# Gated values split in fp16 and turned by DMA, with the forward transform in fp16, in a long-convolution and gated-MLP layer

## The chip, the cores and the metric

The kernel runs on one core of a Trainium2 chip. The metric is the device time of one execution in microseconds (us); the median of several executions is compared. Profiles are of one execution. Engines: PE (matrix multiplication; PEld are its weight loads), DVE (vector), ACT (scalar and activation), POOL (general SIMD), SP (here the issuer of nearly all DMAs).

## The reference

Eight sequences x of 512 rows and 512 channels pass through an attention-like block and a gated MLP, each with a residual and a normalization behind it:

```python
u = x @ in_proj_w.T + in_proj_b              # 1536 channels
uc = conv(u, short_w) + short_b              # causal, 3 taps, per channel
x0, x1, v = split(uc, 3)                     # 512 channels each
v = v * x1                                   # the gated values
v = irfft(rfft(v, 2L) * rfft(k, 2L))[:L] + v * filter_bias   # k: a filter made by a small sine network
y = v * x0
x = layernorm(x + y @ out_proj_w.T + out_proj_b)
h = silu(x @ Wg.T) * (x @ Wu.T)              # 1408 hidden, W = (wq - 128) * scale
x = layernorm(x + h @ Wd.T)
```

## The kernel before

The work is cut into 16 half sequences n (all 512 rows, 256 channels each, as two chunks c of 128) and, for the MLP, 16 pairs m of row blocks. A program written out as a list of steps in `program()` runs over n = 0 to 19 with eleven beats each; every engine walks the same list in order and runs its own part of each step, waiting on semaphores. Within a beat `beat_steps` puts: the gate and up projection `gu` of one hidden block of an earlier pair (m = n - 4 or n - 3), the readers of what PE produced in the beat before, PE's shared products (`ip`, `iv`, `op`, `tv`, ...), then `silu`, the spectral products `mul` (DVE) and `acc` (POOL), `hmul`, `hhi`, `hlo` and the down projection `dn`. `setup_steps` spreads the preparation of the weights over n = 0 to 2 (`wmax`, `wscale`, `stage`, `spec`, `code`), and two tables, `FILLING` and `EMPTYING`, move single steps behind others, in the first few and the last few halves.

A half goes through these steps. `ip` projects one chunk for one of V, X1, X0 into a PSUM bank; `conv` applies the three taps (ACT, then two DVE instructions, lines 780, 1041, 1044); `v1` (POOL, line 872) multiplies V by X1 in place, so that `cv` holds the gated values with channels on partitions and time along the columns. `tv` (PE, line 1250) turns them: two groups of four 128x128 transpositions into a PSUM bank. `vsplit` takes the high part out of the bank (ACT, line 789) and the rest (DVE, line 1050) into `vT_hi` and `vT_lo`, in reduced float32. `fw` (PE, `three`, lines 1159 to 1161) is the forward transform of one 128-row block j: high times high, high times low, low times high, for real and imaginary part, six matmuls of 256 columns. `mul` (DVE, line 1068) and `acc` (POOL, lines 879 to 886) multiply by the filter's spectrum and add up, `iv` (PE, line 1276) transforms back, `y` (DVE, line 1077) multiplies by X0, `z` splits, `op` projects, `ln1`, `stat`, `var`, `norm` normalize; `resid` (POOL, line 902) adds a bias to the residual rows ahead of `ln1` (line 1083). The input x of later sequences is scaled with `xmax` (line 921) and `xscale` (lines 942 to 950) and split into `xT_hi` and `xT_lo` (lines 756, 1026; the first two sequences, lines 761, 1031). The normalized rows of pairs 1 to 12 are turned by DMA already: `x2part` splits them into fp16 `parts`, and SP issues four DMA transposes per pair (`x2dma`, line 662).

What `fw` waits for, before:

```python
pe.wait_ge(*read_of(use["tv", n, j // 2]))
if k >= 2:
    pe.wait_ge(made_done, made["mul", n - (j < 2), (j + 2) % 4, 3, 1] + 1)
```

`dn` waits for `hlo` of its own hidden block (line 1147), `gu` for the `hmul` two blocks earlier.

## Time and profile before

| | |
|---|---|
| median of 3 executions | 990.19 us (988.64 to 991.0) |
| the profiled execution | 989.24 us |
| its span | 987.4 us |
| PE, DVE busy | 955.4, 762.8 us |
| POOL, ACT busy | 555.6, 437.2 us |
| TensorE clock granted, mean | 0.995 |

The span runs from the first to the last instruction of the program; the execution's own time is 1.84 us longer. Busy time is the time in which an engine has at least one instruction under way; matmuls are pipelined, so that the duration of one (273 ns for 256 columns) is more than the distance to the next, and the cost of one is read from start to start. An idle time is shown in brackets with what ended it.

### The profile page before, as it was taken

The page shows a single profiled execution, that of the slowest core. Times are in us where ns is not written, and L with a number is a line of the kernel's source. Part 1 is how long each engine was busy: PE and PEld are TensorE (multiplying, and loading weights), DVE is VectorE, ACT ScalarE, POOL GpSimd, SP SyncE. Part 2 cuts the span into 40 slices and gives each one's busy share as a digit, 9 for nine tenths or more (in the row PEclk, how much of TensorE's full clock was granted, in tenths as well). Part 3 has the DMA queues.
Part 4 walks back from the last instruction along what each step waited for, and adds up shares of the span by engine and source line. Part 5 has one row for each costly group of instructions (what it writes and reads, how often), then busy time and mean ns, then how long its engine had stood idle before and what let it go on. Part 6 is the DMA issues. An engine that isn't in the chain of part 4 may idle for free.

```text
span 987.4 us, 17405 instructions
## 1 busy us (share of the span) xinstructions
PE 955.4 (97%) x6210; PEld 665.8 (67%) x6210; DVE 762.8 (77%) x1441; ACT 437.2 (44%) x940; POOL 555.6 (56%) x628
## 2 busy tenths in 40 slices
PE   6888999999999999999999999999999999999996
PEld 3345667667676767667676676767677676787774
DVE  6788896887888788787887878787887777686454
ACT  3687543434354343534444343543445344334342
POOL 0268885474747556474765647475564747575210
PEclk9999999999999999999999999999999999999998
DMA  9434400221101211221012211012111110101100
GB/s 300 134 128 131 105 1 1 45 64 22 44 17 27 65 23 43 44 58 27 3 44 44 64 23 44 16 28 65 22 44 23 43 22 10 36 1 44 44 21 22
DMA packets 98953, 47.97 MB, mean 49 GB/s; under 512 B 80048, under 2 KB 84784, under 8 KB 98868
## 3 DMA queue, kind: packets, MB, share of 16 engines
q1 hardware_dynamic: 98370, 46.79, 18.2%
q8 instruction: 49, 0.80, 0.4%
q14 instruction: 36, 0.29, 0.1%
q10 hardware_dynamic: 498, 0.08, 0.0%
HBM read 32.17 MB, written 8.39 MB: 41 GB/s over the span
## 4 chain that ended last, share of the span: by engine, by line
PE 75%; DVE 9%; issue 5%; POOL 4%; ACT 3%; POOLq 0%; DVEq 0%; ACTq 0%
PE gate_up L1316 12%; PE gate_up L1317 12%; PE bank L1159 9%; PE bank L1160 9%; PE bank L1161 9%; PE down L1328 6%; PE down L1329 6%; PE bank L1276 4%; DVE tmp L1068 2%; POOL acc L879 1%; PE spectrum L1159 1%; PE spectrum L1160 1%; PE spectrum L1161 1%; DVE hid_lo L1147 1%; POOL acc L886 1%
## 5 line engine op out<-in xcount | busy, mean ns | idle before, releaser
L885 POOL TENSOR_TENSOR acc<-acc,tmp 128x256 f32<-128x256 f32 x160 | 122.7, 767 | 136.6 <-DVE tmp L1068 124.6
L1068 DVE TENSOR_TENSOR tmp<-spectrum,filt 128x512 f32<-128x512 f32 x256 | 172.7, 681 | 0.5 <-PE spectrum L1161 0.5
L831 ACT ACTIVATE hid<-gate_up,gate_scale 128x256 f32<-128x256 f32 x176 | 82.9, 471 | 195.7 <-PE gate_up L1317 195.6
L1316 PE MATMUL gate_up<-x2T_hi,wg_sb 128*128 128x256 f16 x704 | 163.3, 273 | 0.0
L1317 PE MATMUL gate_up<-x2T_lo,wg_sb 128*128 128x256 f16 x704 | 163.3, 273 | 0.0
L1317 PE MATMUL gate_up<-x2T_lo,wu_sb 128*128 128x256 f16 x704 | 163.3, 273 | 0.0
L1316 PE MATMUL gate_up<-x2T_hi,wu_sb 128*128 128x256 f16 x704 | 163.2, 273 | 0.0
L879 POOL TENSOR_TENSOR acc<-acc,tmp 128x512 f32<-128x512 f32 x96 | 125.3, 1306 | 55.3 <-DVE tmp L1068 55.0
L1159 PE MATMUL bank<-xT_hi,win_hi 128*128 128x512 f16 x360 | 138.1, 384 | 7.2 <-DVE cx L1044 2.3
L838 ACT ACTIVATE hid_hi<-hid 128x256 f16<-128x256 f32 x176 | 73.4, 417 | 145.4 <-DVE hid L1141 145.4
L1160 PE MATMUL bank<-xT_lo,win_hi 128*128 128x512 f16 x360 | 137.8, 383 | 0.0
L1161 PE MATMUL bank<-xT_hi,win_lo 128*128 128x512 f16 x360 | 137.5, 382 | 0.0
L1328 PE MATMUL down<-wd_sb,hid_hi 128*128 128x512 bf16 x352 | 134.0, 381 | 1.8 <-DVE hid_lo L1147 1.3
L1329 PE MATMUL down<-wd_sb,hid_lo 128*128 128x512 bf16 x352 | 133.4, 379 | 0.0
L1147 DVE TENSOR_TENSOR hid_lo<-hid,hid_hi 128x256 f16<-128x256 f32 x176 | 111.2, 632 | 26.0 <-ACT hid_hi L838 26.0
L1141 DVE SCALAR_TENSOR_TENSOR hid<-gate_up,hid_scale,hid 128x256 f32<-128x256 f32 x176 | 84.2, 478 | 60.1 <-ACT hid L831 60.0
L886 POOL TENSOR_TENSOR acc<-acc,tmp 128x256 f32<-128x256 f32 x160 | 118.8, 742 | 0.0
L780 ACT ACTIVATE cx<-bank,conv_bias,taps_x 128x1 f32<-128x1 f32 x183 | 76.8, 489 | 92.5 <-PE bank L1161 92.1
L1316 PEld LDWEIGHTS gate_up<-x2T_hi,wg_sb 128*128 128x128 bf16 x704 | 68.9, 98 | 26.9 <-DMA x2T_lo<-parts 2.2
L1041 DVE SCALAR_TENSOR_TENSOR cx<-bank,taps_x,cx 128x511 f32<-128x511 f32 x61 | 45.4, 744 | 53.1 <-ACT cx L780 53.1
L1317 PEld LDWEIGHTS gate_up<-x2T_lo,wg_sb 128*128 128x128 bf16 x704 | 68.9, 98 | 24.5
L1317 PEld LDWEIGHTS gate_up<-x2T_lo,wu_sb 128*128 128x128 bf16 x704 | 68.9, 98 | 8.0
(204 smaller groups left out, 1770.8 us busy)
## 6 DMA issues: line engine op xcount, KB each, us to landing
x<-in_x SPq DMA_DIRECT2D x28, 256.0 KB, 2.9
out<-x SPq DMA_DIRECT2D x28, 256.0 KB, 2.1
xstage<-in_x SPq DMA_DIRECT2D x96, 64.0 KB, 2.5
xstage<-in_x SPq DMA_DIRECT2D x12, 256.0 KB, 3.8
more_stages<-in_win SPq DMA_DIRECT2D x7, 256.0 KB, 5.3
x<-in_win SPq DMA_DIRECT2D x5, 256.0 KB, 5.3
acc<-in_decay SPq DMA_DIRECT2D x4, 256.0 KB
x2T_hi<-in_wu SPq DMA_DIRECT2D x4, 256.0 KB, 2.9
```

The lines of the kernel that those rows point to most:

```text
L879: G.tensor_tensor(acc[:, i, :, :], acc[:, i, :, :], temp_of(first), ALU.add).then_inc(temp_added, 1)
L885: G.tensor_tensor(acc[:, i, 0, :], acc[:, i, 0, :], t[:, 1, :], ALU.subtract)
L886: G.tensor_tensor(acc[:, i, 1, :], acc[:, i, 1, :], t[:, 0, :], ALU.add).then_inc(temp_added, 1)
L1068: TT(dst, spectrum[j % 2][:, :, :], k_part, ALU.mult).then_inc(made_done, 1)
L1147: TT(hid_lo[:, k % 2, :], hid[:, k % 2, :], hid_hi[:, k % 2, :], ALU.subtract).then_inc(h_lo_done, 1)
L1159: mm(out_ap, ah, bh, start=k == 0, stop=False)
L1160: mm(out_ap, ah, bl, start=False, stop=False)
L1161: last = mm(out_ap, al, bh, start=False, stop=k == n - 1)
L1316: mm(dst, w[:, kb, rows(q)], x2T_hi[:, kb, ts], start=kb == 0, stop=False)
L1317: last = mm(dst, w[:, kb, rows(q)], x2T_lo[:, kb, ts], start=False, stop=kb == CB - 1)
L1328: mm(down[b][:, :], hid_hi[:, k % 2, rows(b)], wd_sb[:, q, :], start=q == 0, stop=False)
L1329: last = mm(down[b][:, :], hid_lo[:, k % 2, rows(b)], wd_sb[:, q, :], start=False, stop=q == HB - 1)
```

## The change

The gated values are split before they are turned. For each half, DVE takes the greatest magnitude of each partition over its two chunks (`vmax`, 1024 columns) and makes a power of two of it (`vscale`, four instructions on one column); ACT writes the scaled high part in fp16 into `v_parts`, DVE the scaled rest. SP issues four DMA transposes per half, from `v_parts` into one of two buffers each of `vT_hi` and `vT_lo`, now fp16. The forward matrix is split in fp16 with a fixed scale of 1024; `fw` waits for all four transposes and multiplies in fp16. `y` multiplies by the scale that undoes both. The 128 transpositions on PE, their reads out of PSUM and their use of banks are gone. `vmax` and `vscale` stand at the end of beat 6, `vsplit` of chunk 0 and 1 in beats 7 and 8 (before, the two groups were read in beats 8 and 9); in the first halves the tables place them, and `wscale`, `wtaps` and `scales` of the last weights move from beat 6 to beat 7 of n = 0.

```diff
 LOW_BY_POOL = (4, 5)
+FWD_FLOAT = 6
+FWD_SCALE = 2.0 ** 10
 V, X1, X0 = 0, 1, 2
...
         steps += [("ip", n, *PROJECTION_OF_BEAT[beat])]
-    if beat in (7, 8) and ips and n not in (1, 2):
-        steps += [("tv", n, beat - 7)]
-    if beat == 6 and n in (1, 2):
-        steps += [("tv", n, 0), ("tv", n, 1)]
     if beat == 1 and out:
...
 
-READER = {"ip": "conv", "iv": "y", "op": "ln1", "tv": "vsplit", "xt": "xsplit", "x2t": "x2split", "xs": "xscale"}
+READER = {"ip": "conv", "iv": "y", "op": "ln1", "xt": "xsplit", "x2t": "x2split", "xs": "xscale"}
 
...
     steps += readers([p for p in earlier if p[0] not in ("xt", "x2t")])
+    if beat in (7, 8) and n < HALVES:
+        steps += [("vsplit", n, beat - 7)]
     spectra = [("fw", n - 1, j) for j in SPECTRUM_OF_BEAT.get(beat, ())] if convs else []
...
             steps += [("xsplit", following, beat - 7)]
+    if beat == 6 and n < HALVES:
+        steps += [("vmax", n), ("vscale", n)]
     if n == 3 and beat in (1, 2, 3, 4):
...
             steps += [("wmax", k) for k in range(7, 13)]
-        elif beat == 6:
-            steps += [("wscale", 2), ("wtaps", 2)]
+        elif beat == 7:
+            steps += [("wscale", 2), ("wtaps", 2), ("scales", )]
         steps += [("stage", k) for k in STAGE_OF_BEAT.get(beat, ())]
-        if beat == 6:
-            steps += [("scales", )]
     if (n, beat) in SPEC_OF_BEAT:
...
     ("spec", 1, 1): [("stage", k) for k in range(7, 11)],
-    ("vsplit", 0, 0): [("xmax", 1, tb) for tb in range(TB)],
+    ("v1", 0, 1): [("wmax", 7), ("wmax", 8), ("vmax", 0), ("vscale", 0)],
+    ("spec", 0, 1): [("vsplit", 0, 0), ("vsplit", 0, 1)],
+    ("stage", 12): [("xmax", 1, tb) for tb in range(TB)],
+    ("acc", 1, 2, 2, 1): [("vmax", 2), ("vscale", 2), ("vsplit", 2, 0), ("vsplit", 2, 1)],
     ("ip", 0, 1, 1): [("ip", 0, 0, 2)],
...
     ("ip", 2, 1, 2): [("op", 0, 1)],
-    ("acc", 1, 2, 3, 1): [("conv", 2, 1, 2), ("ln1", 0, 1), ("stat", LN1, 0, 1), ("var", LN1, 0), ("vsplit", 2, 0),
-        ("vsplit", 2, 1), ("norm", LN1, 0)],
+    ("acc", 1, 2, 3, 1): [("conv", 2, 1, 2), ("ln1", 0, 1), ("stat", LN1, 0, 1), ("var", LN1, 0), ("norm", LN1, 0)],
     ("x2t", 0, 0): [("mul", 1, 3, 3, 0), ("acc", 1, 3, 3, 0), ("mul", 1, 3, 3, 1), ("acc", 1, 3, 3, 1)],
...
     ("acc", 2, 3, 3, 1): [("op", 1, 1), ("ln1", 1, 1)],
-    ("silu", 0, 9): [("tv", 3, 1), ("dn", 0, 8)],
-    ("acc", 3, 0, 0, 0): [("vsplit", 3, 1)],
+    ("silu", 0, 9): [("dn", 0, 8)],
     ("acc", 3, 0, 0, 1): [("gu", 0, 10)],
...
         steps = program()
-        use = count(steps, "xt", "ip", "tv", "iv", "op", "x2t")
+        use = count(steps, "xt", "ip", "iv", "op", "x2t")
         convs = count(steps, "conv")
...
         wd_sb = sb("wd_sb", [P, HB, D], BF16)
-        fwd_hi, fwd_lo = (sb(f"fwd_{n}", [P, 2 * P], F32R) for n in ("hi", "lo"))
+        fwd_hi, fwd_lo = (sb(f"fwd_{n}", [P, 2 * P], F16) for n in ("hi", "lo"))
         inv_sb = sb("inv_sb", [P, 2, P], F32)
...
         cx0 = sb("cx0", [P, CB, L], F32)
-        vT_hi, vT_lo = (sb(f"vT_{n}", [P, TB, W], F32R) for n in ("hi", "lo"))
+        v_parts = sb("v_parts", [P, 2, 2, L], F16)
+        v_inv, v_scale, v_out = (sb(f"v_{n}", [P, 2], F32) for n in ("inv", "scale", "out"))
+        vT_hi, vT_lo = (sb(f"vT_{n}", [P, 2, TB, W], F16) for n in ("hi", "lo"))
         acc = sb("acc", [P, TB, 2, W], F32)
...
         v_hi_done, z_hi_done, z_lo_done = sem("v_hi_done"), sem("z_hi_done"), sem("z_lo_done")
+        v_max, v_step, v_scaled, v_lo_done, vt_in = (sem(n) for n in ("v_max", "v_step", "v_scaled", "v_lo_done", "vt_in"))
+        fwd_scaled = sem("fwd_scaled")
         res_biased, x2_hi_done, x2_lo_done = sem("res_biased"), sem("x2_hi_done"), sem("x2_lo_done")
...
                             sp.dma_start_transpose(dst[:, :, rows(pair_block(m, b))], parts[:, b, part, :]).then_inc(x2t_in, 16)
+                elif kind == "vsplit":
+                    n, c = at
+                    if n > 1:
+                        sp.wait_ge(spectrum_ready, TB * (n - 1))
+                    for part, dst, done in ((0, vT_hi, v_hi_done), (1, vT_lo, v_lo_done)):
+                        sp.wait_ge(done, 2 * n + c + 1)
+                        sp.dma_start_transpose(dst[:, n % 2, :, rows(c)], v_parts[:, c, part, :]).then_inc(vt_in, 16)
                 elif kind == "store":
...
                             A(float_slot(k), float_slot(k), ACT.Copy, scale=of_group(g, w_scale)).then_inc(stage_scaled, 1)
+                    elif k == FWD_FLOAT:
+                        A(floats[k][1], float_slot(k), ACT.Copy, scale=FWD_SCALE).then_inc(stage_hi, 1)
+                        act.wait_ge(stage_hi, k + 1)
+                        A(float_slot(k), float_slot(k), ACT.Copy, scale=FWD_SCALE).then_inc(fwd_scaled, 1)
                     else:
...
                     if t == V and n > 0:
-                        act.wait_ge(bank_ready, use["tv", n - 1, 1] + 1)
+                        act.wait_ge(v_lo_done, 2 * n)
                     elif t == X1:
...
                 elif kind == "vsplit":
-                    n, jp = at
-                    k = use["tv", n, jp]
-                    act.wait_ge(bank_ready, k + 1)
-                    if n > 0:
-                        act.wait_ge(spectrum_ready, TB * (n - 1) + 2 * jp + 2)
-                    A(flat(vT_hi[:, 2 * jp:2 * jp + 2, :]), bank_of(k), ACT.Copy).then_inc(v_hi_done, 1)
+                    n, c = at
+                    act.wait_ge(v_scaled, n + 1)
+                    if n:
+                        act.wait_ge(vt_in, 64 * n)
+                    A(v_parts[:, c, 0, :], cv[:, c, :], ACT.Copy, scale=v_scale[:, n % 2:n % 2 + 1]).then_inc(v_hi_done, 1)
                 elif kind == "z":
...
                         G.tensor_tensor(floats[k][2], float_slot(k), floats[k][1], ALU.subtract).then_inc(x0_lo_done, 1)
+                    elif k == FWD_FLOAT:
+                        pool.wait_ge(fwd_scaled, 1)
+                        G.tensor_tensor(floats[k][2], float_slot(k), floats[k][1], ALU.subtract).then_inc(stage_used, 1)
                     elif k not in GROUP_OF_FLOAT:
...
                         op0=ALU.mult, op1=ALU.add).then_inc(bank_read[bank_index[k]], 1)
+                elif kind == "vmax":
+                    n, = at
+                    dve.wait_ge(v1_done, 2 * n + 2)
+                    greatest(v_inv[:, n % 2:n % 2 + 1], flat(cv[:, :, :])).then_inc(v_max, 1)
+                elif kind == "vscale":
+                    n, = at
+                    least = v_inv[:, n % 2:n % 2 + 1]
+                    dve.wait_ge(v_max, n + 1)
+                    TS(least.bitcast(I32), least.bitcast(I32), EXPONENT, None, ALU.bitwise_and).then_inc(v_step, 1)
+                    dve.wait_ge(v_step, 3 * n + 1)
+                    TS(least, least, LEAST_SUM, INTO_RANGE, ALU.max, ALU.mult).then_inc(v_step, 1)
+                    dve.wait_ge(v_step, 3 * n + 2)
+                    Vv.reciprocal(v_scale[:, n % 2:n % 2 + 1], least).then_inc(v_scaled, 1)
+                    TS(v_out[:, n % 2:n % 2 + 1], least, 1.0 / FWD_SCALE, None, ALU.mult).then_inc(v_step, 1)
                 elif kind == "vsplit":
-                    n, jp = at
-                    k = use["tv", n, jp]
-                    dve.wait_ge(v_hi_done, 2 * n + jp + 1)
-                    TT(flat(vT_lo[:, 2 * jp:2 * jp + 2, :]), bank_of(k), f32(flat(vT_hi[:, 2 * jp:2 * jp + 2, :])),
-                       ALU.subtract).then_inc(bank_read[bank_index[k]], 1)
+                    n, c = at
+                    dve.wait_ge(v_hi_done, 2 * n + c + 1)
+                    STT(out=v_parts[:, c, 1, :], in0=cv[:, c, :], scalar=v_scale[:, n % 2:n % 2 + 1], in1=v_parts[:, c, 0, :],
+                        op0=ALU.mult, op1=ALU.subtract).then_inc(v_lo_done, 1)
                 elif kind == "mul":
...
                     sums = bank_of(k)[:, :W].rearrange("p (c t) -> p c t", c=2)
-                    TT(y, sums, y, ALU.mult).then_inc(bank_read[bank_index[k]], 1)
+                    dve.wait_ge(v_step, 3 * n + 3)
+                    STT(out=y, in0=sums, scalar=v_out[:, n % 2:n % 2 + 1], in1=y, op0=ALU.mult, op1=ALU.mult)\
+                        .then_inc(bank_read[bank_index[k]], 1)
                 elif kind == "ln1":
...
                     mm(sums_of_set(which), ones[:, :], of_set(which, w_stat), start=True, stop=True).then_inc(sums_done, 1)
-                elif kind == "tv":
-                    n, jp = at
-                    k = use["tv", n, jp]
-                    dst = free_bank(k)
-                    pe.wait_ge(v1_done, 2 * n + 2)
-                    for j in range(2):
-                        for c in range(2):
-                            last = nc.tensor.transpose(dst[:, (2 * j + c) * P:(2 * j + c + 1) * P], cv[:, c, rows(2 * jp + j)],
-                                                       ident[:, :])
-                    last.then_inc(bank_ready, 1)
                 elif kind == "fw":
...
                     k = TB * n + j
-                    pe.wait_ge(*read_of(use["tv", n, j // 2]))
+                    pe.wait_ge(vt_in, 64 * (n + 1))
                     if k >= 2:
...
                     for r in range(2):
-                        last = three(spectrum[k % 2][:, r, :], [(fwd_hi[:, rows(r)], fwd_lo[:, rows(r)], vT_hi[:, j, :],
-                                                                 vT_lo[:, j, :])])
+                        last = three(spectrum[k % 2][:, r, :], [(fwd_hi[:, rows(r)], fwd_lo[:, rows(r)], vT_hi[:, n % 2, j, :],
+                                                                 vT_lo[:, n % 2, j, :])])
                     last.then_inc(spectrum_ready, 1)
```

## Rows read from the trace of the kernel before

**Rows 1.** The page: busy time of each engine, its share of the span, instructions.

```profile
PE 955.4 (97%) x6210; PEld 665.8 (67%) x6210; DVE 762.8 (77%) x1441; ACT 437.2 (44%) x940; POOL 555.6 (56%) x628
```

**Rows 2.** Windows: stretch, its us, busy us of each engine, clock, DMA share, GB/s.

```profile
500.00:600.00 100.00, 99.87 (x671) 70.72 (x670) 79.29 (x145) 42.66 (x94) 59.11 (x66) 1.00 0.16 33
```

**Rows 3.** Timeline of PE, n = 9: start, us, operation, count.

```profile
507.61 0.60 PE L1250 MATMUL bank<-ident,cv 128*128 128x128 f32 x4
...
508.04 0.38 PE L1328 MATMUL down<-wd_sb,hid_hi 128*128 128x512 bf16 x1
...
517.49 0.39 PE L1328 MATMUL down<-wd_sb,hid_hi 128*128 128x512 bf16 x1
```

**Rows 4.** Timeline of PE, n = 8, beats 9 and 10.

```profile
459.75 0.38 PE L1328 MATMUL down<-wd_sb,hid_hi 128*128 128x512 bf16 x1
...
462.15 0.27 PE L1316 MATMUL gate_up<-x2T_hi,wu_sb 128*128 128x256 f16 x1
...
462.26 0.27 PE L1317 MATMUL gate_up<-x2T_lo,wu_sb 128*128 128x256 f16 x1
...
463.81 0.39 PE L1328 MATMUL down<-wd_sb,hid_hi 128*128 128x512 bf16 x1
```

**Rows 5.** Timeline of DVE, n = 9, beats 7 to 9.

```profile
503.06 0.69 DVE L1083 TENSOR_TENSOR x<-bank,x 128x512 f32<-128x512 f32 x1 [2.60 <-POOL x L902]
...
504.55 0.75 DVE L1041 SCALAR_TENSOR_TENSOR cx<-bank,taps_x,cx 128x511 f32<-128x511 f32 x1 [0.80 <-ACT cx L780]
...
510.11 0.68 DVE L1050 TENSOR_TENSOR vT_lo<-bank,vT_hi 128x512 fp32r<-128x512 f32 x1
...
516.77 0.66 DVE L1147 TENSOR_TENSOR hid_lo<-hid,hid_hi 128x256 f16<-128x256 f32 x1 [0.48 <-ACT hid_hi L838]
```

**Rows 6.** Timeline of DVE, n = 8, beats 7 to 9.

```profile
445.03 0.69 DVE L1083 TENSOR_TENSOR x<-bank,x 128x512 f32<-128x512 f32 x1 [2.02 <-POOL x L902]
...
453.91 0.48 DVE L1141 SCALAR_TENSOR_TENSOR hid<-gate_up,hid_scale,hid 128x256 f32<-128x256 f32 x1 [0.64 <-ACT hid L831]
...
459.02 0.66 DVE L1147 TENSOR_TENSOR hid_lo<-hid,hid_hi 128x256 f16<-128x256 f32 x1 [0.48 <-ACT hid_hi L838]
```

**Rows 7.** Groups by line and shape: count, busy us, mean ns, idle before.

```profile
L921 DVE TENSOR_REDUCE x_stat<-xstage 128x1 f32<-128x512 f32 x32 | 21.3, 675 | 4.2 <-DMA xstage<-in_x 4.2
...
L1026 DVE SCALAR_TENSOR_TENSOR xT_lo<-xstage,x_scale,xT_hi 128x512 f16<-128x512 f32 x18 | 13.5, 747 | 1.3 <-ACT xT_hi L756 1.3
```

**Rows 8.** Timeline of DVE: two steps of a scale.

```profile
496.64 0.15 DVE L944 TENSOR_SCALAR x_inv<-x_inv 128x1 int32<-128x1 int32 x1
...
497.02 0.16 DVE L948 RECIPROCAL x_scale<-x_inv 128x1 f32<-128x1 f32 x1
```

**Rows 9.** Line 662, the DMA transposes of x2: ns of an issue, landing.

```profile
L662 SPq DMA_TRANSPOSE x2T_hi<-parts x24: 1189/1253/1290, 175.8 to 809.4; - x24
...
DMA to landing us min/median/max: 2.4/2.5/3.5
```

**Rows 10.** Timeline of DVE in the fill, n = 0, 1, 2, 2.

```profile
40.88 3.04 DVE L921 TENSOR_REDUCE w_stat<-more_stages 128x1 f32<-128x512 f32 x5
...
86.14 0.74 DVE L1031 SCALAR_TENSOR_TENSOR xT_lo<-gate_up,x_scale,xT_hi 128x512 f16<-128x512 f32 x1
...
110.60 0.68 DVE L1083 TENSOR_TENSOR x<-gate_up,x 128x512 f32<-128x512 f32 x1
...
116.44 0.17 DVE L1114 TENSOR_SCALAR var_eps<-moments 128x2 f32<-128x2 f32 x1
```

**Rows 11.** Timeline of POOL in the fill, n = 2.

```profile
109.61 1.29 POOL L872 TENSOR_TENSOR cv<-cv,cx 128x512 f32<-128x512 f32 x1
...
117.17 0.73 POOL L911 TENSOR_TENSOR rstd<-var_eps,minus_half 128x2 f32<-128x2 f32 x1
```

**Rows 12.** Timeline of PE in the fill, n = 2 and 3.

```profile
89.00 0.38 PE L1159 MATMUL gate_up<-xT_hi,win_hi 128*128 128x512 f16 x1 [0.64 <-DVE xT_lo L1031]
...
121.93 0.39 PE L1159 MATMUL bank<-xT_hi,win_hi 128*128 128x512 f16 x1 [0.79 <-DVE x2T_lo L1132]
```

## The prediction

> **What bounds the kernel now.** I read the page first: PE is busy 97% of the span, DVE 77%, no other engine more [rows 1]. The windows view says where: between 500 and 600 us PE works 99.87 of 100 us at the full clock and DVE 79.3 [rows 2]. So in the steady part cutting PE work should cut time; but the timeline shows that PE is not alone. The steady part is a loop over half sequences n, eleven beats each, and in beat 9 the down projection `dn` starts at 517.49, 0.06 us after DVE finished the `hid_lo` it reads (516.77 + 0.66 = 517.43) [rows 3, 5]. For an even n the same pair is `hid_lo` ending at 459.68 and `dn` at 459.75 [rows 4, 6]; a half lasts 517.49 - 459.75 = 57.7 us. Once per half, then, PE meets DVE with nothing between them, and PE time taken out ahead of that point is only won if DVE gets there earlier too. Before about 122 us, in the fill, PE waits for others: at 89.00 for `xT_lo` on DVE, at 121.93 for `x2T_lo` on DVE [rows 12].
>
> **What PE is relieved of.** Four transpositions of gated values take 507.61 to 508.04, 0.43 us; there are two such groups per half, so 0.87 us, and 13.9 us in 16 halves [rows 3]. The forward transform: the `gate_up` matmul ahead of it starts at 462.26 and, at its own pace of 0.11 us (462.15 to 462.26), hands over at 462.37; twelve matmuls of 256 columns later `dn` starts at 463.81, so 0.120 us each [rows 4]. The fp16 form is that of `gate_up`, 0.109 us. 24 per half save 0.26 us, 4.2 us in all. If PE alone set the time, 18.1 us would go.
>
> **What is added.** DVE gets `vmax`, a maximum over 1024 columns; 512 take 0.675 us [rows 7]. Twice that is the upper bound, 1.35, and the lower is 0.68; successive instructions overlap, and I take 1.2. Then three dependent one-column steps, 0.19 us apart as from 496.64 to 497.02 [rows 8], and a fourth that nobody waits for: 0.7. So 1.9 us per half. The two low halves stay DVE work but are now scalar forms on SBUF operands: 0.75 instead of 0.68 us [rows 5, 7], 0.14 per half. ACT's two high halves gain a scale and read SBUF; ACT is busy 44%, and I take nothing, but it now stands behind `vscale`. The output product `y` takes a scalar operand over the same 256 columns; nothing. SP gets four DMA transposes per half: like those of x2 they take 1.25 us each to issue, and 2.5 (at most 3.5) to land [rows 9].
>
> **The steady halves.** `vmax` and `vscale` stand at the end of beat 6. There DVE waits for POOL's `resid`: 2.60 us until 503.06 for an odd n, 2.02 us until 445.03 for an even one [rows 5, 6]. So 1.9 us fits, barely for even n; behind it another 0.80 us of waiting for ACT at 504.55 [rows 5]. If that cover were gone, each half would pay up to 1.9 us. The first low half moves from beat 8 to beat 7, the second from 9 to 8. For odd n DVE has no gap from 504.55 up to the 0.48 us ahead of `hid_lo` at 516.77 [rows 5], so moving changes nothing; two dearer instructions make its end 0.14 later. What PE saves ahead of it, 0.87, becomes a wait at `dn`; of the transform's saving, the four groups of beats 3 and 6 win 0.13. Odd n: zero. For even n DVE has 0.64 us of idle before the `hid` at 453.91 [rows 6]: the low half that moves to beat 7 fills it (0.75, overlapping its neighbour a little), and the one that leaves beat 9 takes 0.6 off the way to `hid_lo`, which comes 0.55 earlier; PE follows, and the transform's 0.26 behind it is won too: 0.8 us. Odd 5 to 13: 0; even 4 to 12: 5 x 0.8 = 4.0; n = 14 and 15, which split no more x and where DVE has spare time, the full 1.1 each; n = 3 half of it, 0.6. Steady part: -6.8 us. Landing, for the even n shown: the last low half ends where the idle before 453.91 ended, at about 453.3; two issues of 1.25 behind that end by 455.9, and at 3.5 us the data are there by 459.4, 3 us ahead of the transform at 462.37. Covered.
>
> **The Trainium skill against this.** The rows say that a 128x512 transpose is issued in 1.25 us and lands within 3.5 [rows 9]. The Trainium skill (VectorE: DVE Perf Modes, The three transpose paths, and its rules for kernel authors) gives a 128x128 transpose 390 ns on TensorE and 1309 ns by DMA, and advises TensorE where a PSUM destination will do. An estimate from that page: four blocks in series are 5.2 us, four DMAs 21 us. The trace's transposes are faster, so the measurement decides the price; what the page's order would make of the time is the last rival below.
>
> A second contact: the two-input form on SBUF takes 0.75 us [rows 7], here mostly without a neighbour. The Trainium skill (SBUF — State Buffer, on the shared port pair) says that a DVE instruction with two SBUF inputs and a GpSimd instruction that reads SBUF exclude each other, so each new low half could wait for a POOL addition. In the steady beats it would change nothing, because POOL is then waiting for the `mul` that follows on DVE.
>
> **The fill.** Here each n costs. n = 0: `vmax` and `vscale` go between the second and third of the `wmax` [rows 10], so the weight scale and the stages behind it come 2 us later; ACT, which the chain of waits then follows, gets two high halves off its list after that point (0.5 each, now done while it was idle): +1.4. n = 1: DVE works without a break into the four `xT_lo` that begin at 86.14 [rows 10], and PE waits at 89.00 for the last of them [rows 12]; 1.9 + 0.14 come on top. Also the transform (1,0) now waits for four landings: low halves at about 86.2 and 86.9, last issue at 88.7, landing at 91.2; only then does the same queue go on to the projection, at 92.5 instead of 89.00: +3.5. n = 2: gated value 1 is finished by POOL at 109.61 + 1.29 = 110.90 [rows 11]; the order puts `vmax`, `vscale` and both low halves ahead of `ln1` at 110.60 [rows 10]. DVE waits to 110.9, 1.9 to 112.8, ACT's high half 0.7, two low halves 1.4: `ln1` at 114.9, 4.3 later. `var_eps` was done at 116.61 and POOL came to it at 117.17 [rows 11], 0.6 of slack: +3.7, which goes through the normalization to PE's wait at 121.93 [rows 12]. I add 0.7, about half of one POOL instruction there [rows 11], for the hand-overs. PE idle in these waits absorbs what PE saves. Sum +9.3; bounds 2 (all but the first DVE time hidden) and 13 (landings at 3.5 us, long low halves).
>
> **Sum.** 989.24 (the profiled run; its span is 987.4) - 6.8 + 9.3 = 991.7. The runs' median, 990.19, lies 0.95 above that run, so 992.7; I say 993. About 0.2% (2 us) is what a measurement here can tell from no change.
>
> **Rivals.**
> A, forecast: the fill loses more than the steady halves win; 990.19 + 2.5 = 993, between 992.2 and 1000. 0.42.
> B, they balance: the fill loses 5 to 8; 990. For it: the waits of the fill overlap, and a later n finds engines less behind. 0.25.
> C, faster: the loss in the fill does not reach the projection at 121.93, because POOL's backlog is the real limit from 95 on and takes up the delays of n = 0 and 1. Then about 1.5 of loss: 990.19 - 6.8 + 1.5 = 985. It decides if the fill loses under 4.8. Against it: PE waits for DVE at 89.00 and 121.93. 0.18.
> D, faster by far: PE sets the time everywhere, 990.19 - 18.1 = 972. Against it: `dn` 0.06 us behind `hid_lo`. 0.05.
> E, slower by far: the gap of beat 6 doesn't cover `vmax` in even or odd halves, and 1.9 us come in 12 of them: 990.19 + 2.5 + 23 = 1016. It decides from an added 2.0 (even) or 2.6 us (odd). 0.07.
> F, transposes late: if the four land 5 us behind the transform's place in 13 halves, +65: 1055. It decides beyond 3 us. Rows 9 speak against it: 3.5 us at most. 0.03. The Trainium skill's order in The three transpose paths (VectorE: DVE Perf Modes), TensorE ahead of DMA, points to this case; no row here shows it.
>
> Faster 0.23 (C, D), same 0.25 (B), slower 0.52 (A, E, F). The range 984 to 1003 leaves out D, E, F and a part of C, under 0.2. The forecast's own range is 992 to 1000.
>
> **What would show it.** Right: L1250 gone; the transform at 0.109 us per matmul; `vmax` of about 1.2 us inside DVE's wait of beat 6; odd n with a new PE wait of about 1 us before `dn` of beat 9; the time of an odd half about as before and that of an even one 0.8 us less; the projection of n = 3 some 9 us later than 121.9. Wrong: PE without waits in beat 9 (then C or D), the first projection of n = 3 at 122 to 125 (C), PE waiting at the transform (F), DVE without idle time in beat 6 and `ln1` later (E).

## The result, and the profile after

| | before | changed |
|---|---|---|
| median of 4 executions | 990.3 us | 1002.41 us (999.63 to 1003.31) |
| ratio, 95% interval | | 1.012 [1.0096, 1.0144] |
| span of the profiled execution | 987.4 us | 997.8 us |

The change made the kernel 12.1 us slower. The time lies inside the range given (984 to 1003), 0.6 us under its upper end, and 2.4 us outside the forecast's own range of 992 to 1000; the forecast was 993. The profiled execution is the fastest of the four (999.63, 1.8 above its span) and lies 2.8 us under their median, that of before 1.1 under its own. So the spans, 997.8 against 987.4, show +10.4 of the 12.1 us, and the other 1.7 are not in the traces.

The page of the changed kernel (busy time, share of the span, instructions), and below it the instruction row of its DMA queues (packets, MB, their time as a share of 16 engines' span):

```profile
PE 935.9 (94%) x5993; PEld 641.7 (64%) x6082; DVE 798.0 (80%) x1521; ACT 437.9 (44%) x941; POOL 553.3 (55%) x628
...
q8 instruction: 48, 0.79, 0.3%
```

By the page PE works 19.5 us less than before [rows 1], but 89 matmul records are missing in this trace (5993 matmuls, 6082 weight loads), all of the first matmul of a pair in `dn` (L1351). With each put in 0.215 us ahead of its partner, as in the pairs that are complete, 13.5 us less is the estimate. The span is longer all the same: what was saved has become waiting, and more. The view of PE's waits, in parts (what is waited for, us in total, times, longest):

```profile
PE down L1351 <- DVE hid_lo L1180: 10.4, 16, 1.1
...
PE spectrum L1192 <- DMA vT_lo<-v_parts: 4.7, 2, 2.8
...
PE gate_up L1339 <- DMA x2T_lo<-parts: 2.6, 5, 0.9
PE down L1352 <- DVE hid_lo L1180: 2.4, 7, 0.8
```

(The seven waits of L1352 stand where a record of L1351 is missing; about 0.9 of their 2.4 us are waiting.) Before, the wait of `dn` for `hid_lo` was 1.3 us in all, and those for turned data did not occur. To place the loss, the start of the first projection of each half is compared (first matmul of `ip` in PE's timeline, changed minus before; for n = 2 and 3 the rows of before are [rows 12]):

| n | 1 | 2 | 3 | 4 | 9 | 12 | 15 | end of span |
|---|---|---|---|---|---|---|---|---|
| later by, us | 1.2 | 5.4 | 10.8 | 10.9 | 12.6 | 12.6 | 11.0 | 10.4 |

All of it arises before n = 3; the 13 steady halves, which were to give back 6.8 us, give back 0.4. By halves, from one first projection to the next (n = 15 to the end of the span):

| n | 3 | 4 | 5 | 6 | 7 | 8 | 9 | 10 | 11 | 12 | 13 | 14 | 15 |
|---|---|---|---|---|---|---|---|---|---|---|---|---|---|
| longer by, us | 0.1 | 0.3 | 0.5 | -0.1 | 0.6 | 0.3 | 0.0 | -0.6 | 0.5 | -0.6 | 0.0 | -0.9 | -0.6 |

**The fill.** PE's timeline at n = 1 and 2 (the row in 94 us answers to 89.00 in [rows 12]), and under it the windows view of the same stretch (us, busy of PE, PEld, DVE, ACT, POOL, then the granted clock):

```profile
88.80 1.11 PE L1262 MATMUL gate_up<-ident,xstage 128*128 128x128 f32 x4 [2.73 <-DVE cx L1109]
91.88 0.40 PE L1192 MATMUL spectrum<-vT_hi,fwd_hi 128*128 128x256 f16 x1 [1.96 <-DMA vT_lo<-v_parts]
...
94.41 0.63 PE L1192 MATMUL gate_up<-xT_hi,win_hi 128*128 128x512 f16 x1
94.84 0.63 PE L1193 MATMUL gate_up<-xT_lo,win_hi 128*128 128x512 f16 x1
```

```profile
84.00:88.00 4.00, 0.66 (x4) 0.42 (x4) 3.96 (x6) 4.00 (x8) 2.63 (x4) 0.81 0.34 66
88.00:90.00 2.00, 1.11 (x4) 0.71 (x4) 2.00 (x5) 1.65 (x4) 1.86 (x3) 0.50 0.61 165
...
92.00:94.00 2.00, 2.00 (x11) 1.38 (x11) 0.62 (x2) 0.46 (x1) 1.79 (x2) 0.50 0.95 303
...
98.00:100.00 2.00, 2.00 (x15) 1.49 (x14) 0.74 (x2) 1.49 (x4) 0.00 (x0) 1.00 0.21 69
```

PE waits 2.7 us for DVE, then 2.0 for the landing of the turned values. Between and behind these two waits the granted clock is 0.50 (1.2 GHz): the twelve transforms take 94.41 - 91.88 = 2.53 us where twelve at 0.109 take 1.31, and the projection runs at 0.43 instead of 0.215 us per matmul until 96.6. DVE at n = 2 answers to [rows 10], and the first line of it to the line of before above it:

```profile
109.40 1.28 DVE L1068 TENSOR_TENSOR tmp<-spectrum,filt 128x512 f32<-128x512 f32 x2
```

```profile
116.06 1.28 DVE L1099 TENSOR_TENSOR tmp<-spectrum,filt 128x512 f32<-128x512 f32 x2
117.53 1.22 DVE L939 TENSOR_REDUCE v_inv<-cv 128x1 f32<-128x1024 f32 x1 [0.19 <-POOL cv L890]
...
120.11 1.89 DVE L1081 SCALAR_TENSOR_TENSOR v_parts<-cv,v_scale,v_parts 128x512 f16<-128x512 f32 x2 [0.74 <-ACT v_parts L804]
121.93 0.68 DVE L1116 TENSOR_TENSOR x<-gate_up,x 128x512 f32<-128x512 f32 x1
...
127.54 0.17 DVE L1147 TENSOR_SCALAR var_eps<-moments 128x2 f32<-128x2 f32 x1
```

`ln1` comes 11.3 us later than the 110.60 of before; the two `mul` ahead of it were 6.7 late (116.06 against 109.40), so maximum, scale and low halves put 4.7 us between. Of these 11.3 us, 10.6 reach PE's transposition of the normalized rows (129.70 against 119.09). PE before, then PE and the windows in the changed kernel:

```profile
119.09 1.33 PE L1297 MATMUL bank<-ident,x 128*128 128x128 f32 x8 [0.86 <-ACT x L805]
```

```profile
126.57 0.28 PE L1192 MATMUL spectrum<-vT_hi,fwd_hi 128*128 128x256 f16 x1 [2.75 <-DMA vT_lo<-v_parts]
...
129.70 1.94 PE L1320 MATMUL bank<-ident,x 128*128 128x128 f32 x8 [2.30 <-ACT x L820]
...
132.71 0.63 PE L1192 MATMUL bank<-xT_hi,win_hi 128*128 128x512 f16 x1
```

```profile
128.00:130.00 2.00, 0.30 (x2) 0.33 (x3) 1.46 (x4) 1.26 (x2) 0.51 (x1) 0.50 0.77 120
...
132.00:134.00 2.00, 2.00 (x9) 0.90 (x8) 2.00 (x4) 0.27 (x1) 1.86 (x3) 0.50 0.53 80
```

Here PE waits for a landing a second time, 2.75 us, then 2.30 for ACT, and the granted clock is 0.50 again. The first four matmuls of the projection of n = 3 take 1.66 us (132.71 to 134.37) where four at 0.215 take 0.86.

**A steady half.** DVE in n = 9, beats 6 to 9, and PE's `dn` of beat 9 (compare [rows 5] and [rows 3]):

```profile
513.02 1.21 DVE L939 TENSOR_REDUCE v_inv<-cv 128x1 f32<-128x1024 f32 x1
...
514.71 0.13 DVE L1077 TENSOR_SCALAR v_out<-v_inv 128x1 f32<-128x1 f32 x1
515.69 0.69 DVE L1116 TENSOR_TENSOR x<-bank,x 128x512 f32<-128x512 f32 x1 [0.85 <-PE bank L1194]
...
521.92 0.73 DVE L1044 SCALAR_TENSOR_TENSOR xT_lo<-turned,x_scale,xT_hi 128x512 f16<-128x512 f32 x1
...
523.17 0.74 DVE L1081 SCALAR_TENSOR_TENSOR v_parts<-cv,v_scale,v_parts 128x512 f16<-128x512 f32 x1
...
529.37 0.66 DVE L1180 TENSOR_TENSOR hid_lo<-hid,hid_hi 128x256 f16<-128x256 f32 x1 [0.48 <-ACT hid_hi L853]
```

```profile
530.09 0.39 PE L1351 MATMUL down<-wd_sb,hid_hi 128*128 128x512 bf16 x1 [1.09 <-DVE hid_lo L1180]
```

`vmax` and `vscale` fit into the wait of beat 6, with 0.85 us to spare; then DVE, but for 0.57 us of waiting for ACT at 516.96, works through to the 0.48 us ahead of `hid_lo`, and PE, which came 1.09 us early, waits. That is the step forecast for odd halves. What was not forecast are two other things. First, the x2 transposes of the low parts, by lines of their issue (ns min/median/max), before and changed, with the landing (us) of high and low parts in the changed kernel, against 3.5 at most in [rows 9]; and one place, n = 6, in SP's and PE's timelines:

```profile
L662 SPq DMA_TRANSPOSE x2T_lo<-parts x24: 1221/1264/1412, 178.4 to 812.1; - x24
```

```profile
L667 SPq DMA_TRANSPOSE x2T_lo<-parts x24: 1257/1265/2273, 189.8 to 823.7; - x24
...
DMA to landing us min/median/max: 2.4/2.5/4.2
```

```profile
305.78 3.02 SPq L667 DMA_TRANSPOSE x2T_lo<-parts  x2
```

```profile
310.11 0.28 PE L1339 MATMUL gate_up<-x2T_hi,wg_sb 128*128 128x256 f16 x1 [0.44 <-DMA x2T_lo<-parts]
```

Two issues take 3.02 instead of 2.5 us and `gate_up` waits. The DMA view of 305.50 to 307.60 shows what else ran there, one packet of the instruction queue (0.79 MB in 48 packets, 16 KB each):

```profile
q8 instruction: 1, 0.02, 2.6%
```

Second, an `xT_lo` of odd halves takes either 0.73 or 1.29 us. DVE, n = 11, then POOL in n = 11 and n = 9:

```profile
636.47 1.29 DVE L1044 SCALAR_TENSOR_TENSOR xT_lo<-turned,x_scale,xT_hi 128x512 f16<-128x512 f32 x1
```

```profile
636.50 0.72 POOL L904 TENSOR_TENSOR acc<-acc,tmp 128x256 f32<-128x256 f32 x1
```

```profile
521.95 1.29 POOL L904 TENSOR_TENSOR acc<-acc,tmp 128x256 f32<-128x256 f32 x1
```

In n = 11 DVE takes 0.56 longer and POOL 0.72; in n = 9, with the same 0.03 us between the starts, POOL takes 1.29 and DVE's `xT_lo` (521.92) 0.73. The half n = 11 becomes 0.54 longer than before, n = 9 exactly as long. DVE is the one that takes longer in n = 5, 7 and 11, before in n = 7 alone.

### The profile page after: what moved, and what is told of

It reads as the page before. It is cut to its first block, busy times and chain, and to the rows that moved or that the text cites. A ratio compares the mean times of both kernels' runs of the same rounds, so it can differ in the third digit from the quotient of the medians.

```text
span 997.8 us, 17201 instructions
## 1 busy us (share of the span) xinstructions
PE 935.9 (94%) x5993; PEld 641.7 (64%) x6082; DVE 798.0 (80%) x1521; ACT 437.9 (44%) x941; POOL 553.3 (55%) x628
## 4 chain that ended last, share of the span: by engine, by line
PE 58%; DVE 18%; issue 7%; ACT 5%; POOL 4%; DMA 2%; SPq 2%; POOLq 0%; ACTq 0%; DVEq 0%
PE gate_up L1339 9%; PE gate_up L1340 9%; PE bank L1192 8%; PE bank L1194 8%; PE bank L1193 8%; PE down L1352 5%; PE down L1351 4%; DVE tmp L1099 3%; PE bank L1299 3%; DVE hid_lo L1180 2%; DVE hid L1174 2%; SPq L667 2%; DVE v_parts L1081 2%; ACT cx L796 2%; DMA x2T_lo<-parts 2%
## 5 line engine op out<-in xcount | busy, mean ns | idle before, releaser
L1352 PE MATMUL down<-wd_sb,hid_lo 128*128 128x512 bf16 x352 | 133.4, 379 | 6.9 <-DVE hid_lo L1180 2.4
L1192 PE MATMUL bank<-xT_hi,win_hi 128*128 128x512 f16 x352 | 134.7, 383 | 4.3 <-DVE cv L1062 2.2
L1193 PE MATMUL bank<-xT_lo,win_hi 128*128 128x512 f16 x352 | 134.2, 381 | 0.0
L1194 PE MATMUL bank<-xT_hi,win_lo 128*128 128x512 f16 x352 | 134.2, 381 | 0.0
L1180 DVE TENSOR_TENSOR hid_lo<-hid,hid_hi 128x256 f16<-128x256 f32 x176 | 113.4, 644 | 25.9 <-ACT hid_hi L853 25.9
L796 ACT ACTIVATE cx<-bank,conv_bias,taps_x 128x1 f32<-128x1 f32 x177 | 74.1, 488 | 88.5 <-PE bank L1194 88.2
L1351 PE MATMUL down<-wd_sb,hid_hi 128*128 128x512 bf16 x263 | 99.9, 380 | 10.4 <-DVE hid_lo L1180 10.4
```

What stands on the lines that cost most here:

```text
L1180: TT(hid_lo[:, k % 2, :], hid[:, k % 2, :], hid_hi[:, k % 2, :], ALU.subtract).then_inc(h_lo_done, 1)
L1192: mm(out_ap, ah, bh, start=k == 0, stop=False)
L1193: mm(out_ap, ah, bl, start=False, stop=False)
L1194: last = mm(out_ap, al, bh, start=False, stop=k == n - 1)
L1351: mm(down[b][:, :], hid_hi[:, k % 2, rows(b)], wd_sb[:, q, :], start=q == 0, stop=False)
L1352: last = mm(down[b][:, :], hid_lo[:, k % 2, rows(b)], wd_sb[:, q, :], start=False, stop=q == HB - 1)
```

## The experiments

Theory to be tested: the loss is made in the fill, by the scale's DVE time and the landing of the turns; in the steady halves DVE sets beats 7 to 9 and turns PE's saving into waiting. Rivals: the scale costs in every half, or the queue of turns does. All kernels were timed beside the kernel before; "n = 3 later by" and "steady" are read as in the table above (steady: from n = 3 to the end of the span, minus before). These two columns come from one trace of each kernel; the medians come from 4 to 11 executions, and the two need not add up.

| kernel | median, us | ratio to before, 95% | n = 3 later by | steady |
|---|---|---|---|---|
| changed | 1002.41 | 1.012 [1.0096, 1.0144] | +10.8 | -0.4 |
| no_scale | 995.66 | 1.0051 [1.0034, 1.0069] | +5.8 | +1.3 |
| no_turns | 998.89 | 1.0086 [1.0067, 1.0104] | +7.6 | -0.2 |
| scale_alone | 995.36 | 1.0053 [1.0039, 1.0066] | +4.7 | +1.1 |
| refill_n1 | 1001.6 | 1.0113 [1.0097, 1.013] | +12.6 | +1.4 |
| refill_n2 | 1004.55 | 1.0145 [1.0129, 1.016] | +8.9 | +7.9 |
| no_low | 990.85 | 1.001 [1.0, 1.0021] | +10.7 | -10.5 |
| pe_shift | 1002.54 | 1.0127 [1.0113, 1.0141] | +16.4 | -2.8 |
| fp16_alone | 987.58 | 0.9978 [0.9968, 0.9988] | -0.5 | -2.6 |
| fp16_folded | 987.48 | 0.9977 [0.9968, 0.9986] | -0.4 | -0.7 |
| folded_swap | 984.7 | 0.9945 [0.9932, 0.9959] | -1.5 | -3.4 |
| hybrid_pool | 980.47 | 0.9902 [0.9889, 0.9916] | -0.6 | -8.0 |
| hybrid_shift | 975.07 | 0.984 [0.9827, 0.9853] | -0.6 | -13.6 |

**no_scale: the changed kernel without the scale's work**

```diff
-    if beat == 6 and n < HALVES:
-        steps += [("vmax", n), ("vscale", n)]
...
+            Vv.memset(v_scale[:, :], 1.0).then_inc(v_scaled, 1)
+            Vv.memset(v_out[:, :], 1.0 / FWD_SCALE).then_inc(v_step, 1)
```

> The changed kernel without the maximum and the scale of the gated values: a scale of one, set once, stands in for them; both halves, the turns and the fp16 transform stay. Theory (the loss is made in the fill, the steady beats cover the scale): DVE gets back 1.9 us each at n = 1 and n = 2, and part of PE's stretch at half clock near 90 us goes with it; the projection of n = 3 comes 4 to 6 us earlier than in the changed kernel, the steady halves stay as they are; 996 to 999 us. Rival (the scale costs DVE its 1.9 us in each half): 13 steady halves more, 972 to 978 us. Rival (only the landings count): no change, 1002 us.

6.8 us faster than the changed kernel in the median, slightly more than expected. In the traces n = 3 comes 5.0 us earlier, as expected, and the steady halves are no shorter but 1.7 us longer; the changed kernel's trace is of its fastest execution. The rival with a price per half (1.9 us in each of 13) falls. The half clock did not go with the scale: the granted clock is 0.50 from 88 to 92 us here too.

**scale_alone: the kernel before with the scale's work, unused**

```diff
+    if beat == 6 and n < HALVES:
+        steps += [("vmax", n), ("vscale", n)]
...
+    ("acc", 1, 2, 2, 1): [("vmax", 2), ("vscale", 2)],
```

> The kernel before with one part of the change alone: maximum and scale of the gated values are computed on DVE at the places of the changed kernel, and nobody reads them; split, transpositions and transform stay as before. Theory (the fill has no room on DVE, the steady beat 6 has): the projection of n = 3 comes 4 to 6 us later than before, the steady halves stay; 994 to 996 us. Rival (the steady halves pay too): 1.9 us in 13 halves more, above 1010 us. Rival (only together with the turns does it cost): 990 to 991 us.

5.3 us slower than before; in the trace n = 3 comes 4.7 later, and the steady halves are 1.1 longer: in four odd halves instead of one the `xT_lo` takes 1.29 us. Taking the scale out of the one kernel and putting it into the other give the same answer: about 5 us, made in the fill.

**no_turns: the changed kernel with 60 of its 64 turns left out**

```diff
-                    if n > 1:
-                        sp.wait_ge(spectrum_ready, TB * (n - 1))
+                    if n > 0:
+                        continue
```

> The changed kernel with the DMA turns of n = 1 to 15 left out: the transform reads the first half's turned values each time, and waits for the low halves only. Theory (a turn is hidden except once in the fill, at n = 1, where PE waits 2.0 us for the landing and runs at half clock behind it; the waits of gate_up for x2T in n = 4 to 8, 2.8 us, fall together with the fetches of PE's instructions and stay): 2 to 4 us less than the changed kernel, 998 to 1000 us. Rival (the queue of the turns is the price, in the steady beats too, and makes x2T late): the 2.8 us go as well and the landing of n = 2 with them, 993 to 996 us. Rival (the landings are covered everywhere): 1002 us.

3.5 us less, as the first theory said; in the trace n = 3 comes 3.2 earlier. The expectation counts one wait for a landing in the fill, but there are two, and both are gone: 2.2 us are won between n = 1 and 2 and 0.8 between n = 2 and 3. `gate_up` still waits for x2T, and an x2 pair is still issued late, with nothing else turned on that queue (PE's waits, and SP's timeline at n = 6):

```profile
PE gate_up L1341 <- DMA x2T_lo<-parts: 2.6, 5, 0.8
```

```profile
301.34 3.37 SPq L667 DMA_TRANSPOSE x2T_lo<-parts  x2
```

So the twice as many transposes are not what makes x2T late.

**pe_shift: more instructions on PE, no more work**

```diff
+            more = {("xt", 0, 0): 48, ("fw", 0, 0): 28, ("xt", 1, 3): 26, ("fw", 2, 1): 28, ("x2t", 0, 0): 28}
...
+                idle_steps(more.get((kind, *at), 0))
```

> The changed kernel with 158 more instructions in PE's stream before n = 3, each a wait that is long satisfied, at five places where PE is idle; no work is changed. They move the 16 KB fetches of PE's instructions by about 12 us against the beats. Theory (a DMA transpose that a fetch meets is issued 0.3 to 1.4 us later, and the waits of gate_up for x2T come from that): in n = 4 to 8 no x2 transpose takes over 1.4 us to issue, the 2.6 us of waits of gate_up for x2T go, 999 to 1001 us; the turns that meet a fetch are others. Rival (the transposes are slow because there are twice as many): long issues stay at the same places, 1002 us. What the 158 steps cost in the fill, up to 3 us, comes on top in both.

The fetch at n = 6, 1.0 us behind the half's first projection in the changed kernel, comes 9.6 us ahead of it here. SP at n = 6:

```profile
308.43 2.50 SPq L667 DMA_TRANSPOSE x2T_hi<-parts  x2
310.98 2.57 SPq L667 DMA_TRANSPOSE x2T_lo<-parts  x2
```

No wait of `gate_up` for x2T is left in the list, and the steady halves are 2.8 us shorter than before instead of 0.4. The total hides it: the added steps cost 5.6 us in the fill, more than the 3 expected. Counted over the 14 traces of this study, a DMA transpose behind 130 us that no 16 KB instruction packet overlaps never takes over 1.44 us to issue (972 of them); 120 overlap one, and 79 of these take longer, up to 2.71.

**refill_n1 and refill_n2: another order in the fill**

```diff
+    ("ip", 2, 0, 0): [("fw", 1, 0), ("fw", 1, 1)],
```

> The changed kernel with one step of PE's order moved: the first projection of n = 2 ahead of the transforms (1,0) and (1,1). Theory (PE waits 2.0 us for the landing and works off twelve transforms at half clock while the projection is ready): the projection of n = 2 comes 2.5 to 3.5 us earlier and n = 3 by 2 to 3; 999 to 1000.5 us. Rival (DVE needs the products of (1,0) early, and the products of the fill become late by as much): 1002 to 1004 us.

The stretch from n = 1 to n = 2 became 2.9 us shorter than in the changed kernel, as expected, and the next one 2.8 us longer. POOL, which adds the products of n = 1 and then multiplies the gated values of n = 2, works without a gap of 0.2 us from 104 to 123; products that come later on PE reach it later; that this is the reason is read from the timeline and not tested. In this run n = 1 also began 1.9 us later than in the changed kernel, before the edit takes effect, so the total says little.

```diff
+    ("x2split", 0, 1): [("vmax", 2), ("vscale", 2), ("vsplit", 2, 0), ("vsplit", 2, 1)],
+    ("iv", 1, 3): [("gu", 0, 0), ("gu", 0, 1), ("conv", 3, 0, 0), ("y", 1, 3), ("fw", 2, 0), ("fw", 2, 1)] +
+        [(kind, 2, 0, i, part) for i in range(3) for part in range(2) for kind in ("mul", "acc")],
```

> The changed kernel with another order in the fill, at n = 2 alone: maximum, scale and both splits of n = 2 stand behind the x2 transposition's readers instead of ahead of the first ln1, and the transform and products (2,0) behind the first two gate_up. Theory (the 4.7 us by which ln1 slipped at n = 2 are carried whole to the projection of n = 3 and to the end): the projection of n = 3 comes 4 to 6 us earlier, 996 to 998 us. Rival (POOL's backlog holds the fill in any case): 1001 to 1003 us. Rival (the products (2,0), now later, make the first hidden blocks late by as much): 1000 to 1004 us.

The same again: 4.3 us won between n = 2 and n = 3 as expected, 6.8 lost between n = 3 and 4. DVE waits 2.48 us for the spectrum and makes the products (2,0) from 141.85 on, and the first `hid_lo` stands behind them. The last rival was right. As far as these two orders show, the fill's loss is work on engines that have no gap there; putting it elsewhere in the fill moves it on.

**no_low: DVE without the low halves from n = 3 on**

```diff
                     n, c = at
+                    if n > 2:
+                        continue
                     dve.wait_ge(v_hi_done, 2 * n + c + 1)
```

> The changed kernel with DVE's low halves of the gated values left out from n = 3 on: the low buffers keep the values of n = 2 and are turned as they are; all else stays. DVE loses 1.4 us per half in beats 7 to 9. Theory (PE's saving is turned into waits for hid_lo because DVE sets the pace of beats 7 to 9): the waits of dn for hid_lo, 12.8 us in all, fall to under 5, the steady halves become 0.8 to 1.4 us shorter in nearly all of n = 3 to 14, 988 to 992 us. Rival (another engine, ACT or POOL, sets these beats): waits stay, 1000 to 1003 us.

The fill is as in the changed kernel, the steady halves are 10.5 us shorter. PE's waits for `hid_lo`, 12.8 us in the changed kernel (about 11.3 without the missing records), are now

```profile
PE down L1354 <- DVE hid_lo L1183: 3.1, 7, 0.6
```

DVE sets these beats: 1.4 us of DVE work per half decided whether PE could keep its saving.

**fp16_alone, fp16_folded, folded_swap: the fp16 transform without the turns**

```diff
-                    TT(y, sums, y, ALU.mult).then_inc(bank_read[bank_index[k]], 1)
+                    STT(out=y, in0=sums, scalar=1.0 / FWD_SCALE, in1=y, op0=ALU.mult, op1=ALU.mult)\
```

> The kernel before with one part of the change alone: forward matrix and gated values split in fp16, without a scale for the values, the output product multiplied by the inverse of the matrix's constant scale; the transpositions stay on TensorE. Theory (PE meets DVE once per half, so PE time is won in even halves only): half of the 4.2 us of PE time, 987 to 989 us. Rival (PE sets the time in every half): the whole 4.2 us, 985.5 to 986.5 us. Rival (the output product with a scalar, 0.47 instead of 0.41 us, lengthens DVE in odd halves): 990 to 991 us.

2.4 us faster than before, as expected: the half of the change that adds next to no DVE work (0.06 us per output product) pays.

```diff
-A(filt[:, d, r, :], filter_banks[(2 * d + r) % 2], ACT.Copy)
+A(filt[:, d, r, :], filter_banks[(2 * d + r) % 2], ACT.Copy, scale=1.0 / FWD_SCALE)
```

> As fp16_alone, but the inverse of the matrix's constant scale is multiplied into the filter's spectrum once in the setup, so that the output product is again a plain product (0.41 instead of 0.47 us, four per half, one of them ahead of the hid_lo of beat 9). Theory (DVE sets beats 7 to 9 of each half): 0.06 to 0.2 us per steady half, 0.7 to 2.4 us under fp16_alone, 985 to 987 us. Rival (the output products are covered): 987.5 us as fp16_alone.

A miss: no gain. The even halves are as in fp16_alone, so the output products are covered; and in five odd halves instead of two the `xT_lo` takes 1.29 us. That was tested by moving this one instruction:

```diff
-            for kind, *at in steps:
+            later = {("vsplit", n, 0): [("xsplit", (n + 1) // 2, 0)] for n in range(5, HALVES - 2, 2)}
+            for kind, *at in moved(steps, later):
```

> As fp16_folded, with one instruction moved on DVE alone: in odd n from 5 to 13 the first xT_lo of the next sequence stands behind vT_lo instead of ahead of ln1, so that it no longer begins within 0.03 us of POOL's subtraction of 256 columns. Theory (the two exclude each other, and in five odd halves DVE loses 0.56 us by it, which PE waits for): these xT_lo take 0.74 instead of 1.30 us, each such half 0.4 us less, 985 to 986 us. Rival (DVE is not short of time there): 987.5 us as fp16_folded.

No `xT_lo` over 0.75 us is left; n = 5, 7, 9, 11 and 13 are 0.55 to 0.57 us shorter each than in fp16_folded, 2.8 us in the median. DVE and POOL at n = 11:

```profile
621.25 0.74 DVE L1037 SCALAR_TENSOR_TENSOR xT_lo<-turned,x_scale,xT_hi 128x512 f16<-128x512 f32 x1
```

```profile
620.08 0.73 POOL L896 TENSOR_TENSOR acc<-acc,tmp 128x256 f32<-128x256 f32 x1
```

**hybrid_pool and hybrid_shift: what the runs point to**

```diff
+TURNED = 3
...
+                    if n < TURNED:
+                        pe.wait_ge(*read_of(use["tv", n, j // 2]))
+                    else:
+                        pe.wait_ge(vt_in, 64 * (n - TURNED + 1))
...
+                elif kind == "vpart":
+                    n, c = at
+                    pool.wait_ge(p_hi_done, 2 * (n - TURNED) + c + 1)
+                    G.tensor_tensor(v_parts[:, c, 1, :], cv[:, c, :], v_parts[:, c, 0, :], ALU.subtract).then_inc(p_lo_done, 1)
```

> A version put together from what was measured: the kernel fp16_folded up to n = 2 (transpositions on TensorE), from n = 3 on the DMA turns of the changed kernel, without a scale, and with the two low halves as subtractions on POOL instead of DVE. Theory (the fill costs nothing with the transpositions on TensorE; in the steady halves DVE, freed of 1.3 us per half, lets PE keep what it saves, as with the low halves left out): fill within 1 us of before, steady part 8 to 11 us shorter, 978 to 983 us. Rival (POOL's subtractions of 1.3 us delay its additions or meet DVE's instructions at SBUF and take that back): 985 to 988 us.

980.47, as expected: TensorE's transpositions in the fill, DMA turns where PE is the bound, and no new work on DVE. It has no scale of its own for the gated values, so it holds only for values that fit fp16 as they are. Its largest wait of PE is that for x2T, in seven halves:

```profile
PE gate_up L1352 <- DMA x2T_lo<-parts: 5.3, 7, 1.1
```

```diff
                     mm(out_ap, ah, bh, start=k == 0, stop=False)
+                    if more:
+                        idle_step()
```

> As hybrid_pool, with 132 more instructions in PE's stream: eleven waits that are long satisfied inside each projection of n = 1 and 2, one behind each matmul, so that the fetches of PE's instructions come about 10 us earlier against the beats; no work is changed. Theory (hybrid_pool loses 5.3 us because in seven halves a fetch meets an x2 transpose and gate_up waits): no x2 transpose over 1.4 us, these waits go, 975 to 977 us; if the 132 steps are not covered by the matmuls, up to 3 us are lost in the fill. Rival (the transposes of x2 come late because there are eight per half on one queue): the waits stay, 980 us or more.

The x2 transposes (issue, ns) and the steady windows of hybrid_shift:

```profile
L669 SPq DMA_TRANSPOSE x2T_lo<-parts x24: 1197/1264/1273, 177.1 to 799.1; - x24
```

```profile
500.00:600.00 100.00, 98.84 (x659) 68.40 (x669) 82.26 (x152) 44.57 (x99) 64.61 (x72) 1.00 0.21 42
```

The waits for x2T are gone, the fill is unchanged to 0.02 us, and 5.4 us go: 975.07 us, 1.6% under the kernel before. Instructions that do nothing made the kernel faster by moving PE's fetches.

## Why the prediction came out as it did

The direction was right, the size was not: the sum gave +2.5 us, measured are +12.1. Of the 9.6 between, 6.4 arise in the steady halves, 1.5 in the fill, and 1.7 are not in the traces. What came, between 1000 and 1016, stands in no rival, and the upper end of the wide range, 1003, is worked out from none of the terms: that it holds the time by 0.6 us is luck.

**PE's relief** was sized nearly rightly: the six transforms of a block run at 0.109 us per matmul (0.655 us for six), and the transpositions are gone. From n = 3 on PE's busy time, with the missing records put in, is an estimated 12.5 us less, where 14.7 were forecast (1.13 in each of 13 halves); hybrid_shift wins 13.6 there.

**The additions** were sized rightly: `vmax` 1.21 (1.2 forecast), `vmax` and `vscale` together 1.82 from start to end (1.9), low halves 0.74 (0.75). `vmax` is covered by the wait of beat 6; rival E, 23 us more in the steady halves, did not come: scale_alone has +1.1 there.

**The fill, forecast +9.3, measured +10.8.** n = 0 slipped by 1.2 (1.4). It did not last: at DVE's `mul` of 80.18 only 0.1 us was left. But before has a stretch with a granted clock of 0.79 and 0.78 between 60 and 68 us, which the changed run has not; that probably gave the time back, and no run isolates it. n = 2 begins 5.4 late where 4.9 were forecast, the shares of n = 0 and 1: DVE somewhat later than worked out (last `xT_lo` 2.6 late, 2.0 forecast), landing 91.9 (91.2), and the transforms at half clock, 1.2 more, a term that the sum did not have; the projection lost another 1.2 behind it. The total is near because the 1.4 of n = 0, which did not last, made room for the clock: luck. n = 2: `ln1` 4.7 (4.3), and behind it the slack ahead of POOL as worked out; the second wait for a landing, 2.75 us, was not in the sum either, but PE's next step waits for ACT behind `ln1`. By the runs 5 of the 10.8 are the scale's and 3.2 the turns'; the other 2.6, the low halves' and the half clock's share among them, no run isolates. Rival C, a loss under 4.8, fell.

**The steady part, forecast -6.8, measured -0.4. This is the step that failed**, in sizes rather than direction. Odd halves 5 to 13, forecast 0: three are 0.54 to 0.58 longer, +1.6 in all. For n = 5 and 11 that is the 0.56 us of `xT_lo` against POOL; n = 7, where before had the long `xT_lo` too, waits for x2T. Even halves 4 to 12, forecast -4.0: -0.6. Where no fetch interferes, n = 10 and 12, they win 0.58 and 0.61 (0.8 forecast), and pe_shift shows 0.6 for 6 to 12 as well; the waits for x2T ate the others. n = 3: +0.1 (-0.6), with 0.8 lost by its first matmuls at half clock. n = 14 and 15: -1.55 (-2.2). So DVE as the limit of beats 7 to 9 was right, and shown by no_low; missing were two collisions that the trace of before hardly shows: one long `xT_lo` among 20, no x2 issue over 1.41 us among 48.

The Trainium skill (SBUF — State Buffer, SBUF: two separate sides) says that a DVE instruction with two SBUF inputs and a GpSimd instruction that reads SBUF exclude each other, and that the one that starts first holds the ports. The first half agrees with 0.73 against 1.29 us here; the second can't be read from a profile in which DVE shows the earlier start by 0.03 us both when it wins and when it loses. The prediction used the rule for the new low halves, which none of the 26 steady rows shows delayed, and not for an old instruction that the change moves.

**Rival F** was far off: in the median a turn is issued in 1.2 us and lands in 2.4 (maximum 4.9, with a fetch on the way), and outside the fill no transform waited. The Trainium skill's 1309 ns for a DMA transpose of 128x128 (VectorE: DVE Perf Modes, The three transpose paths) is about what one 128x512 takes to issue here. Its advice, TensorE ahead of DMA, held in the fill, where PE has time to spare and waits for data; in the steady halves of hybrid_pool, with the low halves on POOL, the DMA was the better way (-8.0 us against -0.7 in fp16_folded and -3.4 in folded_swap); with the low halves on DVE it was not (-0.4).

**The run to run part.** The forecast put the median 0.95 above the profiled run; it lies 2.8 above. That the fill scatters is seen in the traces: kernels that are the same up to n = 1 reach it 1.2 (changed) or 3.1 and 3.5 us late (refill_n1, refill_n2). The cause was not settled; the granted clock differs between these traces too (48 to 52 us: 1.00, 0.69 and 0.61). A scatter of 2 us in the fill also bounds how far the shares above, each from one trace, can be trusted.

## What to carry over

Work taken off the busiest engine is only won if the engine that it meets at the next hand-over gets there earlier too, so before a change count all that this engine has to do between two meetings, not only what is added: here the two low halves, about 1.4 us of DVE per half that the kernel had before too, decided over 10 us. A step that is free in the steady loop can cost its full time in the fill, where it has no gap to hide in, and the two reorderings of the fill tried here moved that loss on without removing it; use the old way there and the new one where its cover exists. When halves of the same work differ by a fixed 0.5 us, look for two instructions or transfers that meet by chance, and move one of them.

## What the runs showed of the hardware

- When a 16 KB packet of the instruction queue overlaps a DMA transpose in issue, the issue often takes 1.44 to 2.71 us instead of 1.19 to 1.27 (79 of 120; the others are not delayed). With a packet between start of issue and landing the landing takes up to 4.9 us, without one 3.7 at most. The packets follow PE's stream: 158 more instructions there moved them by 10.6 us against the half n = 6, and in the changed kernel they come every 15.6 to 21.5 us behind 130 us. That the 128 transpositions fewer shifted them onto the x2 transposes is concluded from this and from the two traces; no run has them back alone.
- A DVE instruction with two SBUF inputs and a POOL addition that begin within 0.03 us of each other: one of the two takes 0.56 us longer, now the one and now the other (of five such places DVE's takes longer in one before, in three in the changed kernel, in five in fp16_folded).
- Around two waits of PE of 2.7 and 2.0 us the granted clock was 0.50 (1.2 GHz), from 88 until 96.6 us, and around two of 2.75 and 2.30 us again, from 128 until 134.4 us; the matmuls there took twice their time.
